# One group of column-tiled sums of squares behind the products by heads, constant products at the start, and reordered instruction lists

## The diff under test

Both halves' squares are summed in one group of four column tiles of 256 positions, which `a_part` issues for the batch before; it goes to the second half of `kl`, no longer to banks of `tb`, except in the last batch. One copy of 256 elements, `row`, replaces two of 128, and `k_log` waits for it too. In the steady list `out_half(1)` of the batch before now stands ahead of `a_part`. At the start TensorE multiplies constants (`warm`) before and between its first products. All lists, and the order in which the `tb` banks are given out, are new.

```
                 def a_part(d):
 ...
                         mm.then_inc(a_ready, 1)
+                        if not (isinstance(t, int) and t + d == 0):
+                            pe.wait_ge(sq_done, nth(2, t, d - 1, 2))
+                            for k in range(4):
+                                mm = pe.matmul(kl[32 * k:32 * k + 32, HALF:HALF + QUART], ones_p[:, 0:32],
+                                               sq[:, k * QUART:(k + 1) * QUART], start=True, stop=True)
+                            mm.then_inc(ss_ready, 1)
...
-                def squares(half, d):
-                    if live(t, d):
+                def squares_last(half, d):
+                    if last(t, d):
...
-                                mm = pe.matmul(bank[32 * k:32 * k + 32, 0:P], ones_p[:, 0:32], sq[:, n], start=True, stop=True)
...
# k_log
                             wait(pe, a_scaled, 1, t, d - 1, 1)
+                            wait(pe, ss_left, 1, t, d - 2, 1)
...
+                def warm(n):
+                    pe.wait_ge(ones_set, 1)
+                    for _ in range(n):
+                        pe.matmul(ob[:, 0:P], ones_p[:], ones_p[:], start=True, stop=True)
...
# TensorE's lists: start
                 if isinstance(t, int) and t == -1:
+                    warm(11); spread_scale(0)
+                elif isinstance(t, int) and t == 0:
+                    warm(5); k_log(0, 0); warm(6); k_log(1, 0); turn_k(0, 0, 0); spread_scale(1)
+                    turn_k(0, 1, 0); warm(3); turn_k(1, 0, 0); k_log(2, 0); spread_scale(2); turn_k(1, 1, 0)
...
-                    spread_scale(0); k_log(0, 0); spread_scale(1); k_log(1, 0); turn_k(0, 0, 0)
...
# TensorE's list of the steady steps (its beginning)
-                    m_part(1, 3, 0); ffn(1, -2); ffn(2, -2); a_part(0); q_log(4, 0); turn_q(0, 0)
-                    squares(0, -1); out_half(1, -1); k_log(0, 1); turn_q(1, 0); ffn(3, -2); ffn(4, -2)
-                    turn_q(2, 0); squares(1, -1); q_log(5, 0); k_log(1, 1); turn_k(0, 0, 1); turn_k(0, 1, 1)
...
+                    m_part(1, 3, 0); ffn(1, -2); out_half(1, -1); q_log(4, 0); a_part(0); turn_q(0, 0)
+                    ffn(2, -2); turn_q(1, 0); k_log(0, 1); q_log(5, 0); turn_q(2, 0); ffn(3, -2); ffn(4, -2)
+                    ffn(5, -2); k_log(1, 1); turn_k(0, 0, 1); turn_k(0, 1, 1); ffn(6, -2); ffn(7, -2)
...
# ScalarE
-                def row(half, d):
+                def row(d):
...
-                        nc.scalar.copy(nrm[:, half * P:(half + 1) * P], bank_of(t, "ss", half, d)[:, 0:P]).then_inc(taken["ss"], 1)
+                        nc.scalar.copy(nrm[:, 0:QUART], kl[:, HALF:HALF + QUART]).then_inc(ss_left, 1)
```

More of the change, by code:

```diff
@@ L40 @@
         ("kT", 0, 0), ("kT", 1, 0), ("kT", 2, 0), ("kT", 3, 0), ("kT", 4, 0), ("kT", 5, 0), ("kT", 6, 0),
[6 rows of a table removed]
-),
[5 rows of a table removed]
-    B - 1: (
-        ("ss", 0, -1), ("ss", 1, -1), ("qT", 0, 0), ("qT", 1, 0), ("qT", 2, 0),),
-    B: (
-        ("qT", 3, -1),),
[11 rows of a table added]
+    B - 1: (
+),
+    B: (
+        ("qT", 0, -1), ("qT", 1, -1), ("qT", 2, -1), ("qT", 3, -1), ("qT", 4, -1), ("qT", 5, -1),
+        ("qT", 6, -1), ("qT", 7, -1), ("sl", 0, -1), ("xT", 0, -2), ("xT", 1, -2), ("sl", 1, -1),
+        ("xT", 0, -1), ("xT", 1, -1),),
     B + 1: (
-        ("qT", 4, -2), ("qT", 5, -2), ("qT", 6, -2), ("xT", 0, -3), ("qT", 7, -2), ("xT", 1, -3),
-        ("ss", 0, -2), ("ss", 1, -2), ("xT", 0, -2), ("xT", 1, -2),),
+),
 }
-PER = {"qT": 8, "ss": 2, "kT": 8, "xT": 2}
+PER = {"qT": 8, "kT": 8, "xT": 2, "sl": 0}
 TURNS = [(w, n, t + d) for t in range(-1, B + 3) for w, n, d in T_EDGE.get(t, T_ORDER) if 0 <= t + d < B]
@@ L349, in iteration @@
                 if isinstance(t, int) and t == -1:
-                    pass
[L351 to L366, removed]
@@ new lines, in iteration @@
+                    ld_step()
+                elif isinstance(t, int) and t == 0:
+                    ld_c0(); ld_wk(); ld_wv(); ld_pair(0); ld_x0(); ld_small(); ld_pair(1); ld_pair(2)
+                    ld_wo(); ld_pair(3); ld_wq(); ld_ct(0); ld_pair(4); ld_c(1); ld_xa(1); ld_pair(5)
+                    ld_pair(6); ld_ct(1); ld_pair(7); ld_c(2); ld_xa(2); ld_bias(0); ss_store(0); ld_ct(2)
+                    ss_load(0); ld_xr(0); rn_store(0); rn_load(0); ld_c(3); ld_xa(3); ld_ct(3)
+                elif isinstance(t, int) and t == 1:
+                    ss_store(0)
+                elif isinstance(t, int) and t == 2:
+                    ld_xr(-1); ss_load(-1); ld_c(2)
+                elif isinstance(t, int) and t == B - 1:
+                    rn_store(-2)
+                elif isinstance(t, int) and t == B:
+                    rn_load(-3); store(-4); ld_bias(-3); ss_store(-2); ss_load(-2); ld_xr(-2); ss_load(-1)
+                    rn_store(-2); rn_load(-2); rn_load(-1); store(-3); ld_bias(-2); ld_xr(-1); store(-2)
+                    ld_bias(-1); ss_store(-1); rn_store(-1)
+                elif isinstance(t, int) and t == B + 1:
+                    store(-2)
+                elif isinstance(t, int) and t == B + 2:
+                    pass
@@ L471, in out_half @@
                         mm.then_inc(out_ready, 1)
-                def squares(half, d):
-                    if live(t, d):
+                def squares_last(half, d):
+                    if last(t, d):
                         pe.wait_ge(sq_done, nth(2, t, d, half + 1))
-                        bank = bank_for("ss", half, d)
+                        bank = bank_for("sl", half, d)
                         for k in range(4):
                             n = slice(half * HALF + k * P, half * HALF + (k + 1) * P)
-                            if last(t, d):
-                                mm = pe.matmul(bank[:, k:k + 1], sq[:, n], ones_p[:, 0:1], start=True, stop=True)
-                            else:
-                                mm = pe.matmul(bank[32 * k:32 * k + 32, 0:P], ones_p[:, 0:32], sq[:, n], start=True, stop=True)
-                        mm.then_inc(turned["ss"], 1)
+                            mm = pe.matmul(bank[:, k:k + 1], sq[:, n], ones_p[:, 0:1], start=True, stop=True)
+                        mm.then_inc(turned["sl"], 1)
                 def spread_last(half, d):
@@ L489, in spread_last @@
                         pe.wait_ge(a_scaled, nth(1, t, d, 1))
+                        pe.wait_ge(ss_left, nth(1, t, d - 1, 1))
                         pe.wait_ge(diag_done, 4 * half + 4)
@@ new lines, in iteration @@
+                    warm(11); spread_scale(0)
+                elif isinstance(t, int) and t == 0:
+                    warm(5); k_log(0, 0); warm(6); k_log(1, 0); turn_k(0, 0, 0); spread_scale(1)
+                    turn_k(0, 1, 0); warm(3); turn_k(1, 0, 0); k_log(2, 0); spread_scale(2); turn_k(1, 1, 0)
+                    products(); spread_scale(3); k_log(3, 0); turn_k(2, 0, 0); m_part(0, 0, 0)
+                    m_part(0, 1, 0); turn_k(2, 1, 0); q_log(0, 0); m_part(0, 2, 0); m_part(0, 3, 0)
+                    q_log(1, 0); q_log(2, 0); turn_k(3, 0, 0); spread_scale(4); turn_k(3, 1, 0)
+                    m_part(1, 0, 0); q_log(3, 0); m_part(1, 1, 0); m_part(1, 2, 0); q_log(4, 0)
+                    m_part(1, 3, 0); q_log(5, 0); a_part(0); turn_q(0, 0); spread_scale(5); k_log(0, 1)
+                    turn_q(1, 0); turn_k(0, 0, 1); spread_scale(6); q_log(6, 0); turn_k(0, 1, 1); k_log(1, 1)
+                    q_log(7, 0); turn_q(2, 0); turn_q(3, 0); turn_k(1, 0, 1); k_log(2, 1); turn_k(1, 1, 1)
+                    spread_scale(7); q_log(0, 1); turn_q(4, 0); m_part(0, 0, 1); m_part(0, 1, 1); k_log(3, 1)
+                    m_part(0, 2, 1); m_part(0, 3, 1); turn_k(2, 0, 1); turn_k(2, 1, 1); q_log(1, 1)
+                    q_log(2, 1); turn_q(5, 0); turn_k(3, 0, 1); out_half(0, 0); turn_k(3, 1, 1); turn_q(6, 0)
+                    q_log(3, 1); m_part(1, 0, 1); turn_q(7, 0); m_part(1, 1, 1); m_part(1, 2, 1)
+                    m_part(1, 3, 1); turn_q(0, 1); q_log(4, 1); out_half(1, 0); a_part(1); k_log(0, 2)
+                    turn_q(1, 1); q_log(5, 1); q_log(6, 1); turn_q(2, 1); k_log(1, 2); turn_k(0, 0, 2)
+                    turn_k(0, 1, 2); turn_k(1, 0, 2); k_log(2, 2); turn_k(1, 1, 2); q_log(7, 1); q_log(0, 2)
+                    m_part(0, 0, 2); turn_q(3, 1); m_part(0, 1, 2); m_part(0, 2, 2); m_part(0, 3, 2)
+                    turn_k(2, 0, 2); turn_k(2, 1, 2); k_log(3, 2); q_log(1, 2); turn_q(4, 1); turn_q(5, 1)
+                    out_half(0, 1); turn_k(3, 0, 2); turn_k(3, 1, 2); q_log(2, 2); turn_x(0, 0); turn_q(6, 1)
+                elif isinstance(t, int) and t == 1:
+                    m_part(1, 0, 1); m_part(1, 1, 1); q_log(3, 1); m_part(1, 2, 1); turn_q(7, 0); ffn(0, -1)
+                    ffn(1, -1); m_part(1, 3, 1); q_log(4, 1); turn_q(0, 1); ffn(2, -1); turn_x(1, -1)
+                    out_half(1, 0); a_part(1); ffn(3, -1); q_log(5, 1); turn_q(1, 1); q_log(6, 1); k_log(0, 2)
```

(202 more changed lines are left out.)

189 lines of the change are left out of this document (24 added, 165 removed), and 26 rows, old and new, of tables (T_EDGE, T_ORDER).

## The program it belongs to

```
for each of 32 batches, x: 128 channels x 1024 positions, c = ctx_4096 likewise
xn  = layernorm(x over positions)
q   = softmax over 64 dims of (Wq xn per head) * 64**-0.5      # 8 heads of 64
k   = softmax over positions of (Wk c);   v = Wv c
out = Wo (heads of (k v^T)^T q) + bo                            # 128 x 1024
x1  = x + out / max(sqrt(sum over channels of out^2), 1e-12) * g * sqrt(128)
y   = x1 + layernorm(x1) W4bit^T + bias                         # W: 1024 x 1024, 4-bit, unpacked
```

## The kernel as it stood

| | before |
|---|---|
| median of three runs | 1465.49 us (1464.91 to 1465.73) |
| profiled execution, its own time | 1464.55 us |
| its span in the trace | 1462.8 us |
| TensorE (PE) busy | 1435.0 us, 98% |
| VectorE (DVE) busy | 1242.7 us, 85% |
| ScalarE (ACT) busy | 948.1 us, 65% |
| GpSimd (POOL) busy | 851.5 us, 58% |
| chain that ended last | PE 94%, DVE 2% |

### One profiled run, no edit

How to read it: one execution, slowest core, us unless ns; L and a number is a source line. 1 busy time by engine, 2 the same in 40 slices (tenths; PEclk the granted TensorE clock), 3 DMA queues, 4 the chain that set the end, 5 groups by cost and what they waited for, 6 DMA issues and landing times.

```text
span 1462.8 us, 27808 instructions
## 1 busy us (share of the span) xinstructions
PE 1435.0 (98%) x8752; PEld 1180.8 (81%) x8752; DVE 1242.7 (85%) x2161; ACT 948.1 (65%) x1628; POOL 851.5 (58%) x790
## 2 busy tenths in 40 slices
PE   7899999999999999999999999999999999999998
PEld 4578888888888888888888888888888888888876
DVE  6998888888888888888888888888888888888872
ACT  5686667666667666667666667666667666667642
POOL 4666555665555665555666555666555656555652
PEclk9899999999999999999999999999999999999999
DMA  4122221222221222221222221222221222221212
GB/s 140 51 88 73 73 87 59 85 101 89 84 86 58 86 101 88 85 86 58 86 101 86 86 86 58 86 101 86 86 86 58 86 101 86 86 86 58 73 73 73
DMA packets 73102, 120.92 MB, mean 83 GB/s; under 512 B 13148, under 2 KB 47188, under 8 KB 73076
## 3 DMA queue, kind: packets, MB, share of 16 engines
q1 hardware_dynamic: 73076, 120.59, 23.9%
HBM read 103.54 MB, written 17.03 MB: 82 GB/s over the span
## 4 chain that ended last, share of the span: by engine, by line
PE 94%; DVE 2%; ACT 1%; issue 1%; POOL 1%; DMA 0%; SPq 0%; DVEq 0%; POOLq 0%; ACTq 0%
PE tb L389 17%; PE ob L237 9%; PE ob L239 8%; PE ob L238 8%; PE yb L237 8%; PE yb L239 8%; PE yb L238 8%; PE ql L237 5%; PE kl L237 4%; PE kl L238 4%; PE kl L239 4%; PE ql L238 4%; PE ql L239 4%; PE kl L454 2%; PE tb L483 2%
## 5 line engine op out<-in xcount | busy, mean ns | idle before, releaser
L1065 POOL TENSOR_TENSOR qs<-qs,q_rz 128x512 f32<-128x512 f32 x256 | 294.2, 1154 | 211.5 <-DVE q_rz L823 211.3
L631 ACT CAST kT_hi<-tb 128x512 fp32r<-128x512 f32 x256 | 147.3, 589 | 138.5 <-PE tb L389 137.8
L237 PE MATMUL yb<-wT_hi,xT_hi 128*128 128x512 f32 x504 | 214.1, 425 | 0.7 <-DVE xT_lo L920 0.6
L609 ACT CAST qT_hi<-tb 128x512 fp32r<-128x512 f32 x256 | 150.3, 587 | 95.8 <-PE tb L389 95.8
L829 DVE TENSOR_TENSOR qT_lo<-tb,qT_hi 128x512 fp32r<-128x512 f32 x256 | 173.2, 677 | 44.4 <-ACT qT_hi L609 44.4
L239 PE MATMUL yb<-wT_hi,xT_lo 128*128 128x512 f32 x504 | 198.9, 395 | 0.0
L238 PE MATMUL yb<-wT_lo,xT_hi 128*128 128x512 f32 x504 | 198.3, 394 | 0.0
L841 DVE TENSOR_TENSOR kT_lo<-tb,kT_hi 128x512 fp32r<-128x512 f32 x256 | 173.7, 680 | 21.3 <-ACT kT_hi L631 20.1
L805 DVE TENSOR_REDUCE q_max<-ql 128x8 f32<-128x512 f32 x256 | 171.9, 672 | 18.7 <-PE ql L239 18.5
L818 DVE TENSOR_REDUCE q_rz<-qs 128x8 f32<-128x512 f32 x256 | 173.2, 677 | 8.0 <-ACT qs L615 7.9
L1084 POOL TENSOR_TENSOR xn_lo<-xa,xn_hi 128x512 fp32r<-128x512 f32 x64 | 84.2, 1315 | 153.8 <-ACT xa L697 153.8
(11 more groups left out here) (121 smaller groups left out, 3452.1 us busy)
## 6 DMA issues: line engine op xcount, KB each, us to landing
cx<-in_ctx_dram SPq DMA_DIRECT2D x32, 512.0 KB, 3.3
xa<-in_x_dram SPq DMA_DIRECT2D x32, 512.0 KB, 3.6
cx<-in_ctx_t_dram SPq DMA_DIRECT2D x32, 512.0 KB, 3.8
x1b<-in_f_bias_dram SPq DMA_DIRECT2D x32, 512.0 KB, 4.6
xr<-in_x_dram SPq DMA_DIRECT2D x32, 512.0 KB, 3.2
nrm<-rn_rows SPq DMA_DIRECT2D x31, 512.0 KB, 3.5
out_dram<-x1b SPq DMA_DIRECT2D x31, 512.0 KB, 2.7
xr<-in_q_t_dram SPq DMA_DIRECT2D x4, 256.0 KB, 4.5
```

What stands on the lines that cost most here:

```text
L237: pe.matmul(dst, w_hi, m_hi, start=start, stop=False)
L1065: nc.gpsimd.tensor_tensor(v, v, q_rz[:, i % 4, :].unsqueeze(2).to_broadcast([P, HEADS, DH]), ALU.mult).then_inc(q_scaled, 1)
```

## Forecast, written ahead of the run

The prediction took TensorE to bound the steady steps, busy 45.00 of 45 us. From 1465.5 us it took 12 us for 31 batches and 3 us for the start, giving 1450.5 us, range 1440 to 1462.

## Measured

Faster: a run takes 0.83% less time than it did.

The kernel after takes 1452.83 us in the median (four runs, 1451.00 to 1455.15), the kernel before 1465.20 us beside it; the ratio is 0.9917, with a 95% interval of 0.9899 to 0.9934. That is 12.4 us less; 1450.5 us was forecast.

What follows compares the result with a forecast made beforehand.

Steps and rivals of the forecast that it cites:

- the merged group: Steady steps, one group for both halves' squares: 0.36 us plus at most 0.36 us less the fixed part, about 0.57 us.
- this change of tiling: Group's new place behind the products by heads: changing to column tiles there costs up to 0.16 us.
- a saving of 0.31 to 0.47 us a batch: TensorE in the steady steps: each batch saves this much; 31 batches save 10 to 15 us, say 12.
- The strongest way to a slower time: Next batch's k products wait 1 us for their bank in 31 steps: about 1481 us; chance of slower 0.12.
- constant products: Kernel start: constants ahead let the first twelve k passes run faster, about 2.4 us, transposes a little more; counted 3 us.
- VectorE's share of busy time: Start, from 20 us on: VectorE is busy 9.21 of 10 us, so part of the start's gain is lost.
- the forecast's 31 batches: Batches counted as saving 10 to 15 us together, say 12; the last batch keeps its own form.
- The term of the steady steps: TensorE-bound steady steps: less TensorE work comes off the time step by step, 12 us over 31 batches.

## Looking back

### Why the forecast of a faster kernel was right, and the start was not

**The main cause.** Both halves' sums of squares now go through TensorE in one stay in the column tiling (weights of 32 columns in place of 128, four tiles side by side), in a kernel whose steady steps are bound by TensorE with no idle time. That takes a steady step from 43.93 to 43.49 us, and 28 steps save 11.8 us of the 12.4 us by which the median fell. With the two groups merged alone, in the lists and the place of before, the step took 43.61 us and the kernel 1454.84 us: 0.32 of the 0.44 us is the merge. The other 0.12 us came with the place and the new order of TensorE's list together. Moving the group away from its new place cost 0.19 us a step, so that the rest of the new order seems to take back about 0.07 us; where stays open.

**What the fixed part is.** A group costs time for its columns and, once, a fixed part. The forecast read this from two spots of the trace: transposes ahead of a group took 0.52 us instead of 0.36 us, and the group 0.36 us for half the columns. It put the merged group at 0.57 us, and 0.57 us was measured. That it met this to the hundredth is luck: it took 0.15 us of the lone group's 0.36 us as fixed, and no row gave that share. Cut again into two groups in the same place, with sixteen matmul records for eight, it took the same 0.57 us; moved behind the next transposes it took 0.57 us too, but the transposes 0.59 instead of 0.41 us and the step 43.68 us. So the price is for going into another tiling and back. The Trainium skill says in "TensorEngine Tiling (Array Packing)", section Key Properties: "Changing tiling mode (not just tile) drains the TensorE". The trace agrees that the change costs time, with 0.19 us more a step for one more stay of its own; it does not show the drain itself.

**The place.** The products by heads have weights of 64 columns (128*64 in their rows), half of the array's 128, and so already leave the ordinary products' full width. With the group right behind them TensorE passes from 64 columns straight to 32: the group starts 1.03 us after them, where an ordinary product started after 1.02 us. The forecast allowed up to 0.16 us for this change of tiling, and a saving of 0.31 to 0.47 us a batch; 0.01 us was paid there, and 0.44 us came.

**The wait that did not come.** The strongest way to a slower time was that the next products of k find their bank still being read, 1 us a step. In the steady step of the kernel after they start at 741.59 us, 3.1 us behind the start of the products by heads (the forecast had about 2 us); VectorE's and ScalarE's reads of that bank (timeline of those engines, the kernel after):

```profile
739.59 0.69 DVE L865 TENSOR_TENSOR a_n<-kl,k_rz 128x512 f32<-128x512 f32 x1 [1.63 <-PE kl L459]
...
740.18 0.37 ACT L695 COPY nrm<-kl 128x256 f32<-128x256 f32 x1 [0.96 <-PE kl L465]
```

Both engines stood waiting for TensorE, were done by 740.55 us and left 1.0 us to spare. The wait exists once, ahead of the loop, in the waits of TensorE of the kernel after (us in total, times, longest us):

```profile
PE kl L237 <- ACT nrm L695: 0.8, 1, 0.8
```

**What failed: the start.** The forecast counted 3 us for constant products that let the first products of k run at 0.23 instead of 0.43 us a pass. The passes did so; yet the loop of steady steps began at 167.54 us, 0.12 us earlier than before, in the fastest execution, and at 170.4 and 171.0 us in two kernels that differ only in the group. Against the kernel before (167.66 us) the start gave nothing or cost up to 3 us; the old start was also seen to end at 164.3 us, in the kernel with the merge alone. The constants seem to have worked: without them the kernel took 1457.70 us and its loop began at 173.06 us. What the forecast missed is that the lists of the start are new as well and are slower by about what the constants bring; it argued the loss from VectorE's share of busy time and had no row for the new order. One such loss in TensorE's timeline of the kernel after:

```profile
23.98 1.17 PE L533 MATMUL yb<-nrm,sq 32*128 32x512 f32 x2 [1.21 <-DVE o L956]
25.09 0.79 PE L237 MATMUL kl<-c_hi,wkT_hi 128*128 128x512 f32 x1
25.68 0.63 PE L238 MATMUL kl<-c_lo,wkT_hi 128*128 128x512 f32 x1
26.11 0.63 PE L239 MATMUL kl<-c_hi,wkT_lo 128*128 128x512 f32 x1
```

and the same product of k, the fourth, in the kernel before:

```profile
29.27 0.50 PE L237 MATMUL kl<-c_hi,wkT_hi 128*128 128x512 f32 x1
29.61 0.40 PE L238 MATMUL kl<-c_lo,wkT_hi 128*128 128x512 f32 x1
29.84 0.40 PE L239 MATMUL kl<-c_hi,wkT_lo 128*128 128x512 f32 x1
```

In the new order TensorE waits 1.21 us for VectorE, and behind that wait the passes are 0.43 us apart, the slower of its two levels (1.2 and 2.4 GHz); in the kernel before they are 0.23 us apart. For these six passes that is 1.2 us, as much as the constants bring on six others. From 20 to 40 us the granted clock is 0.88 in the kernel after and 0.78 to 0.88 in all four profiled kernels with the new start, with the constants or without, and 1.00 in both with the old. A later slow stretch, behind a wait of 2.60 us that ends at 54.55 us, does not tell the two apart: the kernel before has it too, behind a wait of 1.83 us that ends at 53.77 us, and both read 0.76 from 40 to 60 us. What each of the new orders at the start costs was not separated, and the constants were not tried in the old lists, so their worth there stays open.

**The end.** It gave 1.6 us. About 0.4 us of that, by the 0.44 us of a step, is the group of one more batch, which the forecast's 31 batches include; the rest it did not count, and its cause stays open. By the medians the 12.4 us are 11.8 us of the steady steps and 1.6 us of the end, less about 1 us that the start lost, by subtraction; forecast were 12 us and 3 us, which is why 1450.5 us was 2.3 us too low. The term of the steady steps was right by its mechanism; the total also came close because the end made up for part of what the start did not give.

### What to carry to other kernels

Where TensorE has no idle time, count the stays in a tiling, not the matmuls: gather small groups of the same tiling, and put them beside work that changes the tiling anyway. A lone group's price is read as the time from its start to the next start, plus what the work ahead of it takes longer than the same work elsewhere. A gain in the first microseconds is worth only what is left of it where the steady steps begin; read it there, and in more than one execution.

### What the hardware showed that was not expected

- Four column tiles took 0.57 us for 256 positions each, whether in eight or in sixteen matmul records: half the length a record, twice the number, no added time.
- Passing from the 64-column tiles of the products by heads straight to the 32-column tiles of the squares cost 0.01 us more than going to an ordinary product (1.03 for 1.02 us).
- At the start of the kernel before, passes 0.43 us apart stand in a stretch (10 to 20 us) whose granted clock reads 1.00, and so do passes 0.23 us apart in the first 20 us of the kernel after: there the pace of equal passes tells TensorE's level and that column does not.
- The same start, but for the form of one group, brought the loop in between 167.5 and 171.0 us in one execution each of three kernels: a difference of 3 us between starts needs more than one profile.
